# A mixture-of-experts stage with 64 steps of 256 rows and 8 steps of two 128-row blocks, in place of 80 steps of 256 rows

**Trace summary.** How to read it: one execution, slowest core, us unless ns; L and a number is a source line. 1 busy time by engine, 2 the same in 40 slices (tenths; PEclk the granted TensorE clock), 3 DMA queues, 4 the chain that set the end, 5 groups by cost and what they waited for, 6 DMA issues and landing times. The chain is left out here.

```text
span 672.1 us, 17394 instructions
## 1 busy us (share of the span) xinstructions
PE 560.5 (83%) x5131; PEld 480.0 (71%) x5132; DVE 458.6 (68%) x1217; ACT 357.0 (53%) x802; POOL 390.0 (58%) x430
## 2 busy tenths in 40 slices
PE   3999999999999999954206999999999999996642
PEld 3878888787778787843105898898898898896210
DVE  1854677777878787863724787787787787775465
ACT  0445565655656564632205666676676666763023
POOL 5233145868686868667770665565565657657122
PEclk9999999999999999975557999999999999999676
DMA  7012122323232313122392322232222323331872
GB/s 262 17 56 58 49 73 76 101 80 100 78 102 72 110 58 94 45 90 83 94 144 70 84 68 81 73 81 75 75 79 79 86 66 82 91 117 66 316 235 75
DMA packets 60598, 62.84 MB, mean 93 GB/s; under 512 B 14026, under 2 KB 47442, under 8 KB 59409
## 3 DMA queue, kind: packets, MB, share of 16 engines
q1 hardware_dynamic: 43586, 39.67, 20.9%
q0 software_dynamic: 9280, 17.08, 8.2%
q10 hardware_dynamic: 7696, 5.66, 3.2%
HBM read 38.99 MB, written 25.46 MB: 96 GB/s over the span
## 5 line engine op out<-in xcount | busy, mean ns | idle before, releaser
L590 POOL DMA_INDIRECT parts_dram<-arena x160 | 159.5, 997 | 110.2 <-issue 60.5
L753 ACT ACTIVATE arena<-bank,b_s 128x256 f32<-128x256 f32 x320 | 132.4, 466 | 73.2 <-DVE arena L1145 61.4
L571 POOL DMA_INDIRECT rows_dram<-rows,pos x128 | 130.0, 1016 | 60.4 <-issue 35.4
L1477 PE MATMUL bank<-w,arena 128*128 x640 | 123.0, 220 | 1.8 <-DVE arena L1145 1.8
L1478 PE MATMUL bank<-w,arena 128*128 x640 | 122.3, 220 | 0.0
L1479 PE MATMUL bank<-w,arena 128*128 x640 | 121.8, 219 | 0.0
L1231 PE MATMUL bank<-arena,w_hi 128*128 128x256 f16 x320 | 87.7, 274 | 0.9 <-ACT arena L753 0.3
L1232 PE MATMUL bank<-arena,w_lo 128*128 128x256 f16 x320 | 87.6, 274 | 0.0
L1233 PE MATMUL bank<-arena,w_hi 128*128 128x256 f16 x320 | 87.6, 274 | 0.0
L1154 DVE TENSOR_TENSOR arena<-bank,arena 128x256 f32<-128x256 f32 x80 | 33.9, 424 | 61.1 <-PE bank L1479 61.1
L1477 PEld LDWEIGHTS bank<-w,arena 128*128 128x128 f16 x640 | 62.5, 98 | 7.0 <-issue 4.4
(11 more groups left out here) (225 smaller groups left out, 1331.1 us busy)
## 6 DMA issues: line engine op xcount, KB each, us to landing
arena<-rows_dram SPq DMA_DIRECT2D x80, 130.0 KB, 2.2
arena<-parts_dram SPq DMA_DIRECT2D x8, 1024.0 KB, 7.3
w_stage<-in_w1T_dram SPq DMA_DIRECT2D x16, 256.0 KB, 3.9
w_stage<-in_w2T_dram SPq DMA_DIRECT2D x16, 256.0 KB, 3.1
parts_dram<-arena POOLq DMA_INDIRECT x160
arena<-in_xT_dram SPq DMA_DIRECT2D x4, 512.0 KB, 6.8
xT_g<-in_xT_dram SPq DMA_DIRECT2D x8, 256.0 KB, 3.7
arena<-in_x_dram SPq DMA_DIRECT2D x8, 256.0 KB, 3.1
```

Of the source, the lines that this page charges most:

```text
L571: pool.indirect_dma_start(rows_dram, bass.IndirectOffsetOnAxis(ap=pos[p][:, n:n + 1], axis=0), rows[p][:, t, k, :], None).then_inc(sem(f"r ...
L590: pool.indirect_dma_start(parts_dram, bass.IndirectOffsetOnAxis(ap=dst, axis=0), y_s[b % Y_RING][:, i, :], None, bounds_check=limit, oob_i ...
L753: act.activation(hid[p][:, f, :], hb[:, (f % 2) * STEP:(f % 2 + 1) * STEP], ACT.Gelu, bias=b1_s[:, bass.ds(ex, 1), f:f + 1].rearrange("p e ...
L1477: mm(ps, h[:, f, 1, rows_of_i], w2[:, 0, :], start=(f == 0), stop=False)
```

**Starting point.**

| | before |
|---|---|
| median of three runs | 672.57 us |
| the profiled execution: its own time, and its span | 674.03 us, 672.1 us |
| busy: PE, PE weight loads, DVE, ACT, POOL | 560.5, 480.0, 458.6, 357.0, 390.0 us |
| last indirect store of rows to `rows_dram` (POOL), start | 351.31 us |
| L753, gelu of 128x256 (ACT), count, mean | 320, 466 ns |
| L759, copy of 128x512 to float16 (ACT), count, mean | 80, 630 ns |
| L590, indirect store of 128 rows (POOL), count, mean | 160, 997 ns |
| ACT idle before L753 from 400 to 600 us, ended by DVE L1145 | 51.9 us |

**Reference program.**

```python
def _L0_ffn_ref(x, keys, w1, b1, w2, b2, rw, rb):
    E, TOP_K = (16, 4)
    F = 4 * D                                   # D = 128
    diff = x[:, :, None, :] - keys
    dist2 = jnp.sum(diff * diff, axis=-1)
    logits = -dist2 + jnp.einsum('bld,ed->ble', x, rw) + rb
    topv, topi = jax.lax.top_k(logits, TOP_K)
    w = jax.nn.softmax(topv, axis=-1)
    hidden = jax.nn.gelu(jnp.einsum('bld,efd->blef', x, w1) + b1, approximate=False)
    exp_out = jnp.einsum('blef,edf->bled', hidden, w2) + b2
    sel = jnp.take_along_axis(exp_out, topi[..., None], axis=2)
    return jnp.sum(w[..., None] * sel, axis=2)
...
x = _layernorm(x + _L0_ffn_ref(x, ...), axis=-1)
```

**Modification.** The plan counts blocks of 128 rows. It takes up to 64 pairs of blocks of one expert, which run as the 256-row steps of before (8 unrolled and 7 rounds of the loop in place of 9). What is left of each expert, at most 16 blocks in all, is run by 8 mixed steps, unrolled, in two batches of 4: block 0 and block 1 of such a step have experts of their own. A mixed step loads its two blocks by two DMAs; its first layer is 24 products with 128 columns in place of 12 with 256, its gelus are 8 of 128x128 in place of 4 of 128x256, and the second layer uses the weights of each block's expert with the same 26 products. The plan grows from 17 instructions to 32.

```diff
 STEP = 256
 HALVES = STEP // P
-STEPS = -(-(TOPK * TOKENS + E * (STEP - 1)) // STEP)
+PAIRS = TOPK * TOKENS // STEP
+SINGLES = E
+PLANNED = PAIRS + SINGLES
+STEPS = PAIRS + SINGLES // HALVES
 ROWS_RING, Y_RING, HID_RING = 8, 4, 4
 PART_BUFS = 4
-STEPS += -STEPS % ROWS_RING
 REGION = TOKENS + STEP
-MULTIPLES = TOKENS // STEP
+MULTIPLES = TOKENS // P
...
 N_SCALED = 8
-PADS_PLANNED, N_PLAN = 3, 17
+PADS_PLANNED, N_PLAN = 3, 32
 WORD = 4
-WORDS = STEPS // WORD
+WORDS = PLANNED // WORD
...
             load_rows(0)
-            with sp.Fori(1, STEPS // ROWS_RING) as i:
+            with sp.Fori(1, PAIRS // ROWS_RING) as i:
                 load_rows(ROWS_RING * i)
+
+            def load_singles(b0):
+                at = read_plan(step_row, PAIRS + HALVES * b0, ROWS_RING, SPE, E * REGION)
+                for n in range(ROWS_RING):
+                    b, i = b0 + n // HALVES, n % HALVES
+                    if i == 0:
+                        sp.wait_ge(sem(f"parts_sent{b % Y_RING}"), 16 * HALVES * ((PAIRS - ROWS_RING + b) // Y_RING + 1))
+                    sp.dma_start(xg[b][:, i, :], rows_dram[bass.ds(at[n], P), :]).then_inc(sem(f"xg_loaded{b}"), 16)
+
+            for b0 in range(0, ROWS_RING, ROWS_RING // HALVES):
+                load_singles(b0)
...
+            def gelus_mixed(j, b, ex):
+                p = b % 2
+                wait(act, "hid_low", 2 * (j - 1))
+                for f in range(NF):
+                    act.wait_ge(sem("up"), 2 * j + f // 2 + 1)
+                    for n in range(HALVES):
+                        at = (f % 2) * STEP + n * P
+                        ins = act.activation(hid[p][:, f, n * P:(n + 1) * P], banks[2 + 2 * p + f // 2][:, at:at + P],
+                                             ACT.Gelu, bias=b1_s[:, bass.ds(ex[n], 1), f:f + 1].rearrange(
+                                                 "p e f -> p (e f)"), scale=1.0 / W_SCALE)
+                    ins.then_inc(sem("hidden"), 1)
+                    if f == 1:
+                        wait(act, "down", j - HID_RING + 1)
+                        act.wait_ge(sem("hidden"), NF * j + 2)
+                        act.activation(hid16[b % HID_RING][:, 0:2, 0, :], hid[p][:, 0:2, :], ACT.Copy
+                                       ).then_inc(sem("hid_high"), 1)
+
             def gelu_steps(first):
                 ex = read_experts(first, ROWS_RING, ACTE)
                 for b in range(ROWS_RING):
@@ -767,8 +803,12 @@
             pad_experts(act, ACTE, E // 2)
             act.wait_ge(sem("plan"), N_PLAN)
             gelu_steps(0)
-            with act.Fori(1, STEPS // ROWS_RING) as i:
+            with act.Fori(1, PAIRS // ROWS_RING) as i:
                 gelu_steps(ROWS_RING // WORD * i)
+            for b0 in range(0, ROWS_RING, ROWS_RING // HALVES):
+                ex = read_experts((PAIRS + HALVES * b0) // WORD, ROWS_RING, ACTE)
+                for n in range(ROWS_RING // HALVES):
+                    gelus_mixed(PAIRS + b0 + n, b0 + n, ex[HALVES * n:HALVES * n + HALVES])
...
-            planned(v.tensor_reduce(n_steps[:, :], over[:, :, :], AX_X, ALU.add))
-
-            planned(v.tensor_tensor(before_e[:, :, :], n_steps[:, :].unsqueeze(1).to_broadcast([1, E, E]),
-                                    upto[:, :, :], ALU.mult))
-            planned(v.tensor_reduce(last_step[:, :], before_e[:, :, :], AX_X, ALU.add))
-
-            planned(v.tensor_tensor(done[:, :, :], last_step[:, :].unsqueeze(1).to_broadcast([1, STEPS, E]),
-                                    step_no[:, :].unsqueeze(2).to_broadcast([1, STEPS, E]), ALU.is_le))
-            planned(v.tensor_reduce(step_ef[:, :], done[:, :, :], AX_X, ALU.add))
-            planned(v.tensor_tensor(done[:, :, :], done[:, :, :],
-                                    n_steps[:, :].unsqueeze(1).to_broadcast([1, STEPS, E]), ALU.mult))
-            planned(v.tensor_reduce(steps_before[:, :], done[:, :, :], AX_X, ALU.add))
-
-            planned(v.tensor_tensor(row_f[:, :], step_no[:, :], steps_before[:, :], ALU.subtract))
-            planned(v.tensor_scalar(row_f[:, :], row_f[:, :], float(STEP), None, ALU.mult))
-            planned(v.scalar_tensor_tensor(row_f[:, :], step_ef[:, :], float(REGION), row_f[:, :],
+            planned(v.tensor_reduce(n_blocks, over[:, :, :], AX_X, ALU.add))
+
+            second = over[:, :, :].rearrange("p e (m two) -> p e m two", two=HALVES)[:, :, :, 1]
+            planned(v.tensor_reduce(n_pairs, second, AX_X, ALU.add))
+
+            def summed_upto(dst, src):
+                planned(v.tensor_tensor(before_e[:, :, :], src.unsqueeze(1).to_broadcast([1, E, E]),
+                                        upto[:, :, :], ALU.mult))
+                planned(v.tensor_reduce(dst, before_e[:, :, :], AX_X, ALU.add))
+
+            planned(v.memset(pairs_upto, 0.0))
+            planned(v.memset(n_taken, 0.0))
+            summed_upto(pairs_upto[:, 1:E + 1], n_pairs)
+            planned(v.tensor_scalar(pairs_upto, pairs_upto, float(PAIRS), None, ALU.min))
+            planned(v.tensor_tensor(n_taken[:, 0:E], pairs_upto[:, 1:E + 1], pairs_upto[:, 0:E], ALU.subtract))
+            planned(v.scalar_tensor_tensor(n_singles, n_taken[:, 0:E], -float(HALVES), n_blocks, ALU.mult, ALU.add))
+            summed_upto(last_single, n_singles)
+
+            planned(v.tensor_scalar(per_pair, n_taken[:, 0:E], -float(STEP), float(REGION), ALU.mult, ALU.add))
+            planned(v.scalar_tensor_tensor(per_single, n_singles, -float(P), per_pair, ALU.mult, ALU.add))
+            planned(v.scalar_tensor_tensor(per_single, n_taken[:, 1:E + 1], float(STEP), per_single,
                                            ALU.mult, ALU.add))
+            first_taken = pairs_upto[:, 0:1]
+            planned(v.tensor_scalar(first_taken, n_taken[:, 0:1], float(STEP), None, ALU.mult))
+            planned(v.tensor_scalar(row_base[:, 0:PAIRS], step_no[:, 0:PAIRS], float(STEP), None, ALU.mult))
+            planned(v.scalar_tensor_tensor(row_base[:, PAIRS:PLANNED], step_no[:, 0:SINGLES], float(P),
+                                           first_taken.to_broadcast([1, SINGLES]), ALU.mult, ALU.add))
+
+            for first, n, last, per in ((0, PAIRS, pairs_upto[:, 1:E + 1], per_pair),
+                                        (PAIRS, SINGLES, last_single, per_single)):
+                d = done[:, first:first + n, :]
+                planned(v.tensor_tensor(d, last.unsqueeze(1).to_broadcast([1, n, E]),
+                                        step_no[:, 0:n].unsqueeze(2).to_broadcast([1, n, E]), ALU.is_le))
+                planned(v.tensor_reduce(step_ef[:, first:first + n], d, AX_X, ALU.add))
+                planned(v.tensor_tensor(d, d, per.unsqueeze(1).to_broadcast([1, n, E]), ALU.mult))
+            planned(v.tensor_reduce(row_f[:, :], done[:, :, :], AX_X, ALU.add))
+            planned(v.tensor_tensor(row_f[:, :], row_f[:, :], row_base, ALU.add))
             planned(v.tensor_scalar(step_row[:, :], row_f[:, :], float(E * REGION), None, ALU.min))
...
             def turn(j, p, b):
 
-                pe.wait_ge(sem(f"xg_loaded{b}"), 16 // ROWS_RING * (j - b) + 16)
+                if isinstance(j, int) and j >= PAIRS:
+                    pe.wait_ge(sem(f"xg_loaded{b}"), 16 * (PAIRS // ROWS_RING) + 16 * HALVES)
+                else:
+                    pe.wait_ge(sem(f"xg_loaded{b}"), 16 // ROWS_RING * (j - b) + 16)
                 wait(pe, "xgT", j - 1)
                 for hl in range(2):
                     for i in range(HALVES):
@@ -1464,21 +1527,36 @@
                     if f % 2:
                         ins.then_inc(sem("up"), 1)
 
+            def up_mixed(j, p, ex):
+                wait(pe, "xgT", j + 1)
+                for f in range(NF):
+                    wait(pe, "hidden", NF * (j - 2) + 2 * (f // 2) + 2)
+                    for n in range(HALVES):
+                        at = (f % 2) * STEP + n * P
+                        half = slice(n * P, (n + 1) * P)
+                        wh = w1_hi[:, bass.ds(ex[n], 1), f, :].rearrange("p e m -> p (e m)")
+                        wl = w1_lo[:, bass.ds(ex[n], 1), f, :].rearrange("p e m -> p (e m)")
+                        ins = three(banks[2 + 2 * p + f // 2][:, at:at + P], wh, wl,
+                                    xgT[p][:, 0, half], xgT[p][:, 1, half])
+                    if f % 2:
+                        ins.then_inc(sem("up"), 1)
+
             def down(j, b, ex):
 
                 wait(pe, "y_scaled", j - 1)
                 h = hid16[b % HID_RING]
                 for i in range(HALVES):
+                    ex_i = ex[i] if isinstance(ex, tuple) else ex
                     rows_of_i = slice(i * P, (i + 1) * P)
                     ps = banks[6 + b % 2][:, i * D:(i + 1) * D]
                     for f in range(NF):
                         pe.wait_ge(sem("hid_low"), 2 * j + f // 2 + 1)
-                        w2 = w2_16[:, bass.ds(ex, 1), f, :, :].rearrange("p e a m -> p (e a) m")
```

(60 more changed lines are left out.)

**After the run.** The edit saved 0.8% of the run time.

The changed kernel takes 665.49 us (663.26 to 667.72, seven runs), the kernel before 669.96 us (669.22 to 673.99, seven runs): ratio 0.992, 95% interval 0.9891 to 0.9949. It is faster, by 0.8% and not by the 3.3% of the forecast. The profiled execution took 664.84 us with a span of 663.1 us (674.03 and 672.1 us before).

The account below looks back on a forecast made before the run. The prediction took TensorE to limit the expert stage and summed 672.6 - 51 (two loop rounds fewer) + 24 + 3 + 1 + 1 = 650.6 us. It predicted 650.5 us, range 645 to 658 us.

Parts of the forecast that it names:

- The step of the forecast that failed: First layer of a mixed step on TensorE: 24 short products take what 12 long ones did, so no added cost.
- 24 us of steps: TensorE in the expert stage: the eight mixed steps at 2.99 us each take 24 us.
- 3 for reads of experts: Mixed steps: three batches that read experts, in place of one, add perhaps 3 us.
- 1 for ScalarE: Mixed steps: ScalarE's 3.0 us of work is level with TensorE; some waiting, say 1 us over the eight.
- 1 for the tail: Tail: the same, except that its last stores now hold real rows, perhaps 1 us.
- The plan's 15 more instructions: Plan: they add about 5 us to an end at 340.8 us, off the path, before the first load at 355.38 us.
- A gelu of 128x128: ScalarE in mixed steps: about 0.3 us for each such gelu, where one of 128x256 takes 466 ns.
- The forecast's rival: Unrolled mixed steps: waiting on two experts' registers breaks the pipeline, over 6.3 us a step, 676 us; chance of slower 0.01.

**Why the forecast had the direction and missed the size.**

**The main cause.** The forecast was 650.5 us and the kernel took 665.49 us. The missing gain was lost in the instruction stream of TensorE. Where a product takes its weights from an expert that is known only at run time, an instruction before it must set the address from a register (an address instruction), often behind some register arithmetic. A step of two blocks with experts of their own has 26 address instructions and 11 to 16 of arithmetic among its 54 products, where a one-expert step has 14 to 15 and 8 to 11 among 42, and the queue of instructions no longer keeps ahead of the array: steps of 5.06 to 5.62 us (4.03 to 4.06 us while only the first layer is mixed) in place of 2.98 us. With the experts of the mixed steps fixed on TensorE, so that no mixed layer sets an address from a register and all products stay, a step took 3.02 us, the stretch of the last eight steps up to the first load of the final sum 37.9 us in place of 55.9 us, and the kernel 645.6 us. With nothing done to the kernel before but 9 more address instructions a step (and the arithmetic and reads that come with them), a step went from 3.20 to 4.55 us and the kernel from 670.99 to 778.74 us. That these instructions cost the time is shown; the queue itself is in no trace, and is inferred from the starts of the products.

**The step of the forecast that failed.** It said that the first layer of a mixed step costs TensorE no more, since 24 products of 128 columns 0.05 us apart fill the time of 12 of 256 columns 0.11 us apart, and put the eight mixed steps at 24 us. For the array that is right: 54 products took 3.02 us with fixed experts. But it took the products for all that TensorE's queue has to do, and priced neither layer's addresses; that the second layer doubles its addresses with the same 26 products was not seen at all. In the trace, the stretch from the opening of the last 8 steps to the first load of the final sum went from 38.6 to 55.9 us. The forecast allowed some 3 us there beyond an ordinary round of the loop (24 us of steps, 3 for reads of experts, 1 for ScalarE and 1 for the tail, against 25.7 us); it was 17.2 us, out of the 25.8 us that the shorter loop gives back. So the 28 us for the eight steps and their reads were some 43 us (25.7 + 17.2, an estimate), and some 14 us of the gain went there. The forecast took 22 us off; the traced executions differ by 9.2 us, the medians by 4.5 us. It also started from a median of 672.57 us, where seven runs give 669.96 us.

**What hid it.** In the kernel before, TensorE was busy for 97% of the expert stage at the full clock, and a step of 42 products took 2.98 us. That shows that the array is full, not how near the queue is to its own limit. The margin was small: 9 more address instructions a step used it up and cost 1.35 us. The price is not linear from the first one. Unrolled one-expert steps, with 13 address instructions and 5 to 8 of arithmetic among 42 products, ran at 2.99 us with 0.055 us between the starts of 128 columns and 0.11 us behind 256; with the second layer alone fixed, at 8 and 11 to 12 among 54 products, steps took 3.3 to 3.4 us (3.7 and 4.2 us beside a read of experts); at 17 and 12 to 13 they took 4.0 us; at 26 and 11 to 16, 5.1 to 5.6 us, but for the products of the first such step, which took some 4.3 us behind a stretch without addresses. The count of address instructions alone does not set the time: 15 of them and 9 of arithmetic fit behind 42 products in the loop, and 8 and 12 among 54 short ones did not.

The Trainium skill, "Advanced Engine Details and Errata", section "Sequencer Loop", says that a sequencer pushes engine instructions into a queue and executes control instructions in ucode, and that other engine instructions can be read and queued meanwhile. The trace agrees as to a queue that runs ahead: behind a run of products without addresses, 13 products of a mixed step start 0.055 us apart (562.68 to 563.35 us). Then starts spread to 0.12 us, so here the instructions between the products were not hidden for long.

**What was right.** The plan's 15 more instructions end it at 346.1 us, the first load goes out at 355.68 us as against 355.38 us: off the path, as forecast. A gelu of 128x128 takes 0.28 us (0.3 forecast), and ScalarE waited for TensorE (13.3 us from 562 to 612 us), not the other way. Reading the experts in unrolled batches of four is cheap: eight unrolled one-expert steps took 39.2 us to the first load of the final sum, against 38.6 us in the loop. In the changed kernel two such reads left gaps of 1.27 and 0.95 us between products (574.83 and 597.17 us); 3 us were forecast for three.

**The forecast's rival.** It named the waiting on two experts' registers in unrolled code as the way to a slower kernel, with a chance of 0.01, at more than 6.3 us a step. The place was right, and the steps came to 5.06 to 5.62 us. But unrolling was not the cause: with the last eight steps unrolled and run on TensorE with one expert each, the steps ran as fast as in the loop, and that kernel took 646.19 us.

**What stays open.** Address instructions and register arithmetic always came together, so the price of one kind alone isn't known. Nor is it known what the 12 added products of a mixed step cost the queue: with no addresses around them 54 products took 0.03 us more than 42, but among addresses they may add to what it has to work off. Between 17 and 26 address instructions a step grew by 1.0 us or more, some 0.11 us each; 9 added in the loop cost 0.15 us each with what came with them. Of the 9.2 us between the two traced executions the account covers 8.6 us; the medians differ by 4.5 us.

**What to carry to other kernels.**

A step that takes its weights from a register has to set every distinct address on the engine's own instruction stream, and pays once there are more than the queue can keep ahead of. Count the instructions between the products in the compiled program, for the old and the new step, before pricing a change by columns; splitting one dynamic operand into two doubles them even where the columns stay. A busy share near 100% doesn't tell an array that is full from one that is fed too slowly: look at the starts, and at the count of instructions in a window.

**What the hardware showed that was not expected.**

The granted clock fell in the middle of the mixed steps. The windows of the changed kernel:

```profile
575.00:576.00 1.00, 0.05 (x1) 0.00 (x0) 0.84 (x2) 0.00 (x0) 0.00 (x0) 1.00 0.01 0
576.00:577.00 1.00, 0.77 (x7) 0.46 (x7) 0.57 (x3) 0.00 (x0) 0.63 (x1) 1.00 0.27 56
577.00:578.00 1.00, 0.90 (x9) 0.90 (x10) 0.97 (x3) 0.00 (x0) 0.70 (x2) 0.53 0.70 102
578.00:579.00 1.00, 1.00 (x13) 1.00 (x11) 0.00 (x0) 0.44 (x2) 0.82 (x1) 0.50 0.48 104
579.00:580.00 1.00, 1.00 (x12) 1.00 (x11) 0.00 (x0) 0.90 (x4) 0.00 (x0) 0.50 1.00 375
580.00:581.00 1.00, 1.00 (x14) 0.94 (x13) 0.00 (x0) 1.00 (x4) 0.00 (x0) 0.76 1.02 375
```

Between 575 and 576 us, where TensorE read the experts of two batches, it had only the end of one product, and 7 in the next microsecond; then, to about 580.5 us, the clock was at 1.2 GHz, half of what it was before and after. It cost little: in the timeline the products there start 0.11 us apart, and the queue needed nearly that anyway (95 in 9 us, 0.095 us each, later at the full clock). The step in which it fell took 5.62 us, its neighbours 5.55 and 5.38 us.

The final sum, which nothing here changed, took 48.5 to 48.9 us from its first load to the end of the span in the kernel before, the changed one and the one with unrolled one-expert steps, but 45.0 and 44.8 us with the second layer or both layers fixed. In the first 10 us of it the granted clock was 0.50 in the three and 0.59 and 0.61 in the two. That is some 3.5 us, much beside the 4.5 us by which the medians of the two main kernels differ. One execution of each kernel was traced, so it isn't known whether it goes with the kernel or changes from run to run. With the second layer fixed, the traced execution took 649.0 us and the four others 651.84 to 653.32 us, which speaks for the latter; the medians of the two kernels with fixed experts may hold some of it, and the stretches up to the first load don't.
